# An AdaLN block on one core: when the last batch's rows are made and stored, which columns are cleared, and which engine copies turned rows out of PSUM

## The chip, the cores and the metric

The kernel runs on one core of a Trainium2 chip. The metric is the device time of one execution in microseconds (us). Before the change the median of 3 runs is 275.05 us (274.44 to 276.9).

The five engines run their own instruction lists: TensorE (PE in the rows), VectorE (DVE), ScalarE (ACT), GpSimd (POOL) and SyncE (SP), which here only issues DMAs. Semaphores order them.

## The reference, cut to what matters

```python
# x: 4 batches of 512 rows of 128;  mod = silu(c) @ wmod gives sa, ca, ga, sb, cb, gb per batch
h = layernorm(x) * (1 + ca) + sa
a = layernorm(h, gamma, beta)
q, k = l2norm(a @ w_q), l2norm(a @ w_k)          # 16 heads of 8
v = h @ w_v
m = (0.5 + 0.5 * tanh((q @ k.T - 0.27) * 15)) * gate_q * gate_k
x = x + ga * ((m @ v) @ w_o + b_o)
h = layernorm(x) * (1 + cb) + sb                 # the "second norm"
# experts: 8, each row goes to its best 2 with softmax weights; F = 344
y = sum over the 2 of  w * ((silu(h @ Wg[e]) * (h @ Wu[e])) @ Wd[e])
x = x + gb * y
```

## The kernel before, in words

**Attention.** There are four batches (b = 0 to 3) of 512 rows, and for each 16 steps (s = 0 to 15). A step makes scores for four heads (TensorE, L1460, in two pairs), two tanh of 128x1024 (ScalarE, L819), and one step later the values (TensorE, L1473, eight rows of the trace). TensorE's order in a step is: scores(s), the pieces of other work that a table gives to this step, a filler matmul if the step is in HEAT_STEPS (L1620), values(s-1). The pieces prepare the next batch and finish the one before: the turned (transposed) normed rows of batch b+2 ("h"), its projections ("qkv"), the turned q and k, and for batch b-1 the output projection ("wo"), the turned second norm ("h2T"), the router's logits ("logit") and the rank of each row in its expert ("rank"). All these pieces use one PSUM bank R in turn. `claim` (in TensorE's block) waits until the piece before has been copied out; `by_scalar` tells which of two counters, ScalarE's or VectorE's, says so. VectorE copies the turned rows with `prep_hT` (L948) and `post_h2` (L1083).

**Experts.** Rows are scattered by GpSimd's indirect DMAs into a table in memory ordered by expert (L638, eight DMAs a batch), padded to tiles of 128 by eight DMAs of SyncE (L500), and the 39 tiles (SLOTS) are gathered (L483) and worked through in a loop over j. In it TensorE does up(j) (six matmuls, L1571 to L1576, into PSUM), turn(j-1) (transposes of the hidden rows of tile j-1 and of the input rows of tile j+2, L1592) and down(j-2) (L1605). ScalarE does silu(j), then `turned(j-1)`: copies of both. VectorE does hid(j) (L1368), then x_low(j+2) (L1357), the rounding remainder of the turned input rows that turn(j-1) made, then the part of `last_post` that belongs to j. GpSimd scatters the results y (L719). `expert(j)` reads the tile's expert into a register of TensorE's sequencer ahead of up(j).

**The last batch.** The first 17 tiles (EARLY) need only batches 0 to 2. So the last batch's wo, second norm, logits, choice, ranks, addresses and tile counts are spread over the first iterations of the loop: LAST_X1 = 1, LAST_CENTER = 2, LAST_NORM = 3, LAST_TURN = 4, LAST_LOGIT = 5, LAST_RANK = 7, and `paddr` (L1169), the addresses of the padding rows, at j = 8. SyncE then stores the padding (L500), waits for GpSimd's and its own stores, and loads tile 17. turn(14) needs tile 17.

**The end.** All y rows are read back in eight DMAs of 256 KB (L511, L853), and VectorE does for each batch a sum of the two experts' rows (L1383), the product with gb (L1384) and the sum with x (L1385); SyncE stores the batch.

Of the kernel before, what the change touches and what calls it, by code (L numbers as in the profile page):

```python
# [26 lines left out]
P = 128  # L27
# [10 lines left out]
def adaln_block(nc, x, w_q, w_k, w_v, g_q, g_k, w_o, b_o, gamma, beta, Ws, bs, Wg, Wu, Wd, c, wmod, out):  # L38
# [31 lines left out]
    HEAT_STEPS = ((8, 9, 12, 13, 15), (6, 8, 12, 13), (6, 8, 10, 12, 14), (2, 3, 6, 8, 10, 11, 12, 13, 14, 15))  # L70
# [12 lines left out]
    with ctx:  # L83
# [216 lines left out]
        yo_ready = [sem(f"yo_ready{b}") for b in range(B)]  # L300

# [15 lines left out]
        def y_bank(m):  # L317
            return S[:, SPAIRS - 1, 1 if m < EARLY else m % 2]
# [19 lines left out]
        def by_scalar(key):  # L338
            return key[0] in ("q", "gate", "mod", "weight") or key in (("h", 0), ("h2T", B - 1), *(("qkv", 0, tt) for tt in range(TT)))
# [60 lines left out]
        def bank_number(n):  # L400
            return 1 if n >= LAST else n % len(SPARE) if n < FIRST else 0
# [14 lines left out]
        def _(sp):  # L416
# [95 lines left out]
            for b in range(B):  # L512
                sp.wait_ge(yo_ready[b], 1)
                sp.dma_start(outs[:, b], x1[:, b]).then_inc(out_stored, 16)
            sp.wait_ge(out_stored, 16 * B)
# [3 lines left out]
        def _(pool):  # L519
# [133 lines left out]
            g.memset(hid[:], 0.0)  # L653
            g.memset(h2x[:], 0.0)
# [75 lines left out]
        def _(act):  # L730
# [58 lines left out]

            copy_mods(0, MODS_FIRST)  # L790
# [18 lines left out]
            for b in range(B):  # L809
                more = b + 1 < B  # L810
                for s in range(STEPS):
# [9 lines left out]
                    if s == GATE_STEPS[b]:  # L821
# [12 lines left out]
            for j in range(SLOTS + 1):  # L834
                if j < SLOTS:
# [3 lines left out]
                    a.activation(sg[:, j % 2], S[:, j % 2, 0, 0:F], ACT.Silu).then_inc(silu_ready, 1)  # L839
# [3 lines left out]
                if j == LAST_TURN:  # L843
                    r = full("h2T", B - 1)
                    act.wait_ge(ring_full, USE[("logit", B - 2)] + 1)
                    a.activation(h2T[:].rearrange("p t d -> p (t d)"), r[:], ACT.Copy).then_inc(ring_free_act, 1)
# [9 lines left out]
        def _(dve):  # L856
# [191 lines left out]
            def post_x1(b):  # L1048
# [4 lines left out]
                dve.wait_ge(*freed("wo", b))  # L1053
                stats(x1[:, b], st2, mv2, ve2, var2_ready)
# [22 lines left out]
            def post_h2(b):  # L1077
                r = full("h2T", b)
                if b == 0:
                    dve.wait_ge(s_small, 32)  # L1080
                if b >= 1:
                    dve.wait_ge(ring_full, USE[("logit", b - 1)] + 1)
                v.tensor_copy(h2T[:].rearrange("p t d -> p (t d)"), r[:]).then_inc(ring_free, 1)  # L1083

            def post_logit(b):
# [171 lines left out]
            prep_hT(2)  # L1257
# [5 lines left out]
            for b in range(1, B - 1):  # L1263
# [13 lines left out]
                post_h2(b - 1)  # L1277
# [13 lines left out]
                if b + 2 < B:  # L1291
                    prep_hT(b + 2)
# [17 lines left out]
            post_h2(B - 2)  # L1310
# [52 lines left out]
            for j in range(SLOTS + 2):  # L1363
                if j < SLOTS:
                    dve.wait_ge(silu_ready, j + 1)
                    if j >= 2:
                        dve.wait_ge(turn_done, j + 2)
                    v.scalar_tensor_tensor(hid[:, j % 2, 0:F], sg[:, j % 2], xg[:, j % XRING, D + 1:D + 2],  # L1368
                                           S[:, j % 2, 1, 0:F], ALU.mult, ALU.mult).then_inc(hid_ready, 1)
# [10 lines left out]
            for b in range(B):  # L1380
                y = y12[0][:, TT * b:TT * (b + 1)]
                dve.wait_ge(y_loaded[b], 16 * TOP)
                link(v.tensor_tensor(y, y, y12[1][:, TT * b:TT * (b + 1)], ALU.add))  # L1383
                link(v.tensor_tensor(y, y, mod[:, b, 5].unsqueeze(1).to_broadcast([P, TT, D]), ALU.mult))  # L1384
                v.tensor_tensor(x1[:, b], y, x1[:, b], ALU.add).then_inc(yo_ready[b], 1)  # L1385
# [3 lines left out]
        def _(pe):  # L1389
# [87 lines left out]
            def post(b, part):  # L1477
# [9 lines left out]
                else:  # L1487
                    r = claim("logit", b)
# [72 lines left out]
            def up(j, e):  # L1561
# [3 lines left out]
                G, U = S[:, j % 2, 0, 0:F], S[:, j % 2, 1, 0:F]  # L1565
# [63 lines left out]
            pe.wait_ge(tanh_ready, 2 * B * STEPS - 1)  # L1629
# [4 lines left out]
            for j in range(1, SLOTS + 2):  # L1634
# [7 lines left out]
                if j == 1:  # L1642
                    post(B - 1, 0)
# [35 lines left out]
```

## Time and profile before

| | |
|---|---|
| median of 3 runs | 275.05 us (274.44 to 276.9) |
| profiled execution, its own time | 277.76 us |
| its span | 276.0 us |
| TensorE busy | 239.7 us, 87% |
| TensorE weight loads busy | 139.8 us, 51% |
| VectorE busy | 183.2 us, 66% |
| ScalarE busy | 184.7 us, 67% |
| GpSimd busy | 139.8 us, 51% |

In the rows, PE is a matmul and PEld a weight load; a name such as SPq or ACTq is an engine's own queue of DMAs and waits. The busy time of a line is the union of its instructions. A bracket such as [0.72 <-DVE proj L961] is idle time of the engine just before the row and what ended it; where no releaser was found the row says issue. Some matmul records are missing from the trace: of 24 filler matmuls 13 are there.

### The profile page before, as it was taken

The numbers are of one execution on the slowest core, as the hardware profiler recorded it, in microseconds if no ns is written. First come the engines' busy times: TensorE is split into PE (matmuls) and PEld (weight loads), VectorE is DVE, ScalarE is ACT, GpSimd is POOL, SyncE is SP. The second block draws the span as 40 slices with busy tenths as digits, with TensorE's granted clock in tenths as the row PEclk, the third lists the DMA queues.
The fourth block names the chain that finished last, engine by engine and source line by source line (L and its number), as shares of the span: only waits on it lengthen the run. The fifth ranks groups of instructions, "written<-read, shape, count | busy, mean of one in ns | idle before, by whom it ended". The sixth has DMA issues, their size and how long they took to land.

```text
span 276.0 us, 6035 instructions
## 1 busy us (share of the span) xinstructions
PE 239.7 (87%) x1651; PEld 139.8 (51%) x1663; DVE 183.2 (66%) x654; ACT 184.7 (67%) x317; POOL 139.8 (51%) x183
## 2 busy tenths in 40 slices
PE   2999888999999999999989998898979999999400
PEld 1554223333334223333324236798969999999300
DVE  7888988575888686967387462967933455454256
ACT  2473879998899788999988994555634554554100
POOL 6404655833356344797765275265774444544500
PEclk9999999999999799999999999999998999999855
DMA  4440336034443335114553321211323322101183
GB/s 118 136 109 21 104 91 186 4 97 105 121 139 81 97 106 145 40 35 107 152 146 99 75 82 49 53 58 51 120 79 95 84 79 70 41 29 40 38 328 128
DMA packets 25688, 25.79 MB, mean 93 GB/s; under 512 B 6153, under 2 KB 18505, under 8 KB 25657
## 3 DMA queue, kind: packets, MB, share of 16 engines
q1 hardware_dynamic: 21704, 19.62, 25.9%
q0 software_dynamic: 2272, 4.72, 5.1%
q10 hardware_dynamic: 1680, 1.07, 1.2%
q8 instruction: 15, 0.25, 0.4%
q14 instruction: 17, 0.13, 0.1%
HBM read 10.75 MB, written 6.78 MB: 64 GB/s over the span
## 4 chain that ended last, share of the span: by engine, by line
PE 65%; DVE 13%; issue 7%; ACT 7%; DMA 4%; SPq 3%; POOL 1%; ACTq 0%; POOLq 0%; DVEq 0%
PE AV L1473 18%; PE S L1460 9%; PE S L1605 7%; ACT tanh L819 5%; PE R L1403 3%; PE AV L1592 3%; PE R L1413 3%; PE S L1571 2%; PE R L1592 2%; PE S L1574 2%; PE S L1573 2%; PE S L1572 2%; PE S L1575 2%; PE S L1576 2%; PE AV L1509 1%
## 5 line engine op out<-in xcount | busy, mean ns | idle before, releaser
L819 ACT ACTIVATE tanh<-S 128x1024 f32<-128x1024 f32 x128 | 121.6, 1049 | 13.2 <-PE S L1460 12.9
L1473 PE MATMUL AV<-tanh,gvz 128*32 128x512 f32 x512 | 70.9, 612 | 2.9 <-issue 1.7
L719 POOL DMA_INDIRECT yrows<-proj,qkT x39 | 37.8, 968 | 32.6 <-DVE proj L1377 27.0
L839 ACT ACTIVATE sg<-S 128x344 f32<-128x344 f32 x39 | 17.8, 457 | 37.8 <-PE S L1576 36.9
L1460 PEld LDWEIGHTS S<-QA,KA 32*128 32x128 f32 x256 | 14.1, 183 | 57.1 <-ACT tanh L819 36.3
L1368 DVE SCALAR_TENSOR_TENSOR hid<-sg,qkT,S 128x344 f32<-128x344 f32 x39 | 22.3, 572 | 28.7 <-ACT sg L839 27.9
L638 POOL DMA_INDIRECT xrows<-h2x,addr x32 | 31.8, 993 | 13.1 <-issue 8.0
L1460 PE MATMUL S<-QA,KA 32*128 32x512 f32 x256 | 36.5, 499 | 1.4 <-ACT tanh L819 0.9
L1605 PE MATMUL S<-wd,hidT 128*128 (+1 forms) x234 | 33.2, 279 | 0.0
L1605 PEld LDWEIGHTS S<-wd,hidT 128*128 128x128 f32 (+1 forms) x234 | 29.8, 195 | 0.2 <-issue 0.2
L556 POOL TENSOR_TENSOR rstd<-ve,mhalf 128x4 f32<-128x4 f32 x8 | 8.4, 1049 | 24.5 <-DVE ve L912 24.4
L1473 PEld LDWEIGHTS AV<-tanh,gvz 128*32 128x32 f32 x512 | 11.1, 108 | 17.9 <-issue 10.3
L1571 PE MATMUL S<-wgh,KA 128*128 x39 | 16.2, 415 | 2.0 <-ACT tanh L819 1.0
L786 ACT ACTIVATE hidT<-AV 128x384 f32<-128x384 f32 x20 | 9.8, 490 | 5.4 <-PE AV L1592 5.4
L1592 PE MATMUL AV<-ident,hid 128*128 128x128 f32 x60 | 10.2, 281 | 3.0 <-DMA qkT<-xrows 2.0
L1413 PE MATMUL R<-wproj,room 128*128 128x416 f32 x24 | 11.6, 563 | 1.4 <-DVE proj L961 1.1
L1574 PE MATMUL S<-wul,KA 128*128 x39 | 12.6, 324 | 0.0
L1573 PE MATMUL S<-wuh,KA 128*128 x39 | 12.6, 323 | 0.0
L1572 PE MATMUL S<-wgl,KA 128*128 x39 | 12.6, 323 | 0.0
L1575 PE MATMUL S<-wgh,KA 128*128 x39 | 12.5, 321 | 0.0
L1576 PE MATMUL S<-wuh,KA 128*128 x39 | 12.5, 319 | 0.0
L556 POOL TENSOR_TENSOR rstdh<-ve,mhalf 128x4 f32<-128x4 f32 x4 | 4.1, 1033 | 15.9 <-DVE ve L912 15.9
(234 smaller groups left out, 454.3 us busy)
## 6 DMA issues: line engine op xcount, KB each, us to landing
QA<-qkT SPq DMA_DIRECT2D x60, 64.0 KB
KA<-qkT SPq DMA_DIRECT2D x60, 64.0 KB
qkT<-xrows SPq DMA_DIRECT2D x39, 66.0 KB, 1.8
wraw<-in_L_ffn_Wg SPq DMA_DIRECT2D x8, 172.0 KB, 2.9
wraw<-in_L_ffn_Wu SPq DMA_DIRECT2D x8, 172.0 KB, 2.4
xin<-in_L_attn_x SPq DMA_DIRECT2D x4, 256.0 KB, 6.0
wd<-in_L_ffn_Wd SPq DMA_DIRECT2D x8, 128.0 KB
room<-yrows SPq DMA_DIRECT2D x4, 256.0 KB, 4.4
```

Source lines behind the costliest of these rows:

```text
L638: pool.indirect_dma_start(xrows, bass.IndirectOffsetOnAxis(ap=addr[:, k, n:n + 1], axis=0), h2x[:, b % 2, k, tt], None).then_inc(x_stored[ ...
L719: pool.indirect_dma_start(yrows, bass.IndirectOffsetOnAxis(ap=xg.bitcast(I32)[:, j % XRING, D:D + 1], axis=0), yv[:, j % YRING], None).the ...
L819: a.activation(tanh[:, n % 4], S[:, n % SPAIRS], ACT.Tanh, bias=-THRESHOLD * SHARPNESS, scale=SHARPNESS).then_inc(tanh_ready, 1)
L1368: v.scalar_tensor_tensor(hid[:, j % 2, 0:F], sg[:, j % 2], xg[:, j % XRING, D + 1:D + 2], S[:, j % 2, 1, 0:F], ALU.mult, ALU.mult).then_in ...
L1413: mm(r[:, 0:PROJ], hT[:, tt], wproj[:], start=True, stop=True).then_inc(ring_full, 1)
L1460: last = mm(S[:, n % SPAIRS, u], KA[r0:r0 + 32, i, kt * P:(kt + 1) * P], QA[r0:r0 + 32, i, :], start=True, stop=True)
L1473: last = mm(AV[32 * lane:32 * lane + 32, :], gvz[:, kt, i, lane], tanh[:, n % 4, lane % 2], start=s == 0, stop=s == STEPS - 1)
L1571: mm(G, hi, w(wgh), start=True, stop=False)
L1572: mm(G, hi, w(wgl), start=False, stop=False)
L1573: mm(U, hi, w(wuh), start=True, stop=False)
L1592: last = nc.tensor.transpose(turn_bank(m)[:, k - k0], src, ident[:])
L1605: last = mm(y_bank(j)[:, 0:D], hidT[0:rows, j % 3, k], w, start=k == 0, stop=k == FC - 1)
```

## The change

It has five parts.

1. GpSimd clears only the columns of hid and h2x that are read without being written (128x2x40 and 128x16x2 in place of 128x768 and 128x2112).
2. ScalarE, not VectorE, copies the turned rows of batches 2 and 3 ("h") and the turned second norms of batches 0 to 2 ("h2T"; that of batch 3 it copied already). It does so after the two tanh of the step whose piece it is.
3. HEAT_STEPS: batch 1 gets filler matmuls at steps 6, 8, 10, 11, 13 (before 6, 8, 12, 13), batch 2 at 6, 8, 10, 11, 13 (before 6, 8, 10, 12, 14).
4. The last batch: up(0) writes the PSUM pair whose tanh comes one earlier, so that it waits for one tanh fewer; up banks, the bank of the y rows and the ring bank of the last pieces move accordingly. VectorE adds x1 ahead of x_low(3) and puts the mean and variance behind hid(2). TensorE does h2T, logit and rank between up(j) and turn(j-1), not behind down(j-2). ScalarE copies h2T ahead of turned(3). GpSimd stores the last batch's rows before the scatter of tile 5, not of tile 6.
5. The end: for the last batch TensorE sums the two experts' rows (two float32 matmuls of 512 columns with the identity) into PSUM, VectorE multiplies from there and adds in two halves, and each half has its own store.

```diff
-    HEAT_STEPS = ((8, 9, 12, 13, 15), (6, 8, 12, 13), (6, 8, 10, 12, 14), (2, 3, 6, 8, 10, 11, 12, 13, 14, 15))
+    HEAT_STEPS = ((8, 9, 12, 13, 15), (6, 8, 10, 11, 13), (6, 8, 10, 11, 13), (2, 3, 6, 8, 10, 11, 12, 13, 14, 15))
...
         def y_bank(m):
-            return S[:, SPAIRS - 1, 1 if m < EARLY else m % 2]
+            return S[:, 1, 1 if m < EARLY else m % 2]
+
+        def up_banks(j):
+            return S[:, 2 if j % 2 == 0 else 0]
...
-            return key[0] in ("q", "gate", "mod", "weight") or key in (("h", 0), ("h2T", B - 1), *(("qkv", 0, tt) for tt in range(TT)))
+            return key[0] in ("q", "gate", "mod", "weight") or key[0] == "h2T" or key in (("h", 0), *(("h", b) for b in range(2, B)), *(("qkv", 0, tt) for tt in range(TT)))
...
-            return 1 if n >= LAST else n % len(SPARE) if n < FIRST else 0
+            return 3 if n >= LAST else n % len(SPARE) if n < FIRST else 0
...
-            g.memset(hid[:], 0.0)
-            g.memset(h2x[:], 0.0)
+            g.memset(hid[:, :, F:FC * P], 0.0)
+            g.memset(h2x[:, :, :, :, D + 2:ROW], 0.0)
...
-                if j == LAST_RANK - 1:
+                if j == LAST_RANK - 2:
                     store_rows(B - 1, 0, TOP * TT)
                 scatter(j)
...
+            def turned_rows(b):
+                r = full("h2T", b)
...
+                a.activation(h2T[:].rearrange("p t d -> p (t d)"), r[:], ACT.Copy).then_inc(ring_free_act, 1)
...
+                    if b >= 1 and s == H2T_STEPS[b]:
+                        turned_rows(b - 1)
+                    if b + 2 < B and s == H_STEP:
+                        r = full("h", b + 2)
+                        act.wait_ge(ring_full, USE[("qkv", b + 1, TT - 1)] + 1)
+                        a.activation(hT.rearrange("p t d -> p (t d)"), r[:], ACT.Copy).then_inc(ring_free_act, 1)
...
+                if j == LAST_TURN:
+                    turned_rows(B - 1)
                 turned(j - 1)
...
             def last_post(j):
                 if j == LAST_X1:
-                    post_x1(B - 1)
+                    raw_stats(x1[:, B - 1], st2)
                 if j == LAST_CENTER:
+                    moments(st2, mv2, ve2, var2_ready)
                     post_center(B - 1)
...
+                if j == LAST_X1:
+                    post_sum(B - 1)
                 if j + 2 < SLOTS:
                     x_low(j + 2)
...
+                else:
+                    dve.wait_ge(y_summed, 1)
+                    total = S[:, 0, 0].rearrange("p (t d) -> p t d", d=D)
+                    link(v.tensor_tensor(y, total, gb.to_broadcast([P, TT, D]), ALU.mult))
+                    for h in range(2):
+                        t = slice(h * TT // 2, (h + 1) * TT // 2)
+                        v.tensor_tensor(x1[:, b, t], y[:, t], x1[:, b, t], ALU.add).then_inc(yo_ready[b], 1)
...
-            pe.wait_ge(tanh_ready, 2 * B * STEPS - 1)
+            pe.wait_ge(tanh_ready, 2 * B * STEPS - 2)
...
                     up(j, es[j])
-                if j == 1:
+                if j == LAST_X1:
                     post(B - 1, 0)
+                if j == LAST_TURN:
+                    post(B - 1, 1)
+                if j == LAST_LOGIT:
+                    post(B - 1, 2)
+                if j == LAST_RANK:
+                    rank(B - 1)
                 if j <= SLOTS:
                     turn(j - 1)
...
+            for k in range(TOP):
+                if k == 0:
+                    pe.wait_ge(y_loaded[B - 1], 16 * TOP)
+                last = mm(S[:, 0, 0], ident[:], y12[k][:, TT * (B - 1):TT * B].rearrange("p t d -> p (t d)"),
+                          start=k == 0, stop=k == TOP - 1)
+            last.then_inc(y_summed, 1)
```

The order of instructions moves at these places.

TensorE, iteration j = 7 of the expert loop, before: the three rank matmuls (L1500 to L1503) stand behind down(5), right ahead of the register load of up(8).

```order
L1576 MATMUL S<-wuh,KA 128x344
L1592 MATMUL AV<-ident,hid 128x128 x3
L1592 MATMUL AV<-ident,qkT 128x128
L1605 ISA
L1605 MATMUL S<-wd,hidT 128x128
L1605 ISA
L1605 MATMUL S<-wd,hidT 128x128
L1605 ISA
L1605 MATMUL S<-wd,hidT 128x128
L1500 MATMUL S<-before,onesq 128x32
L1501 MATMUL S<-pick,tri 128x32
L1503 MATMUL S<-before,onesq 128x8
```

The same place in the change: they stand right behind up(7), and turn(6) and down(5) stand behind them.

```order
L1603 MATMUL S<-wuh,KA 128x344
L1527 MATMUL S<-before,onesq 128x32
L1528 MATMUL S<-pick,tri 128x32
L1530 MATMUL S<-before,onesq 128x8
L1619 MATMUL AV<-ident,hid 128x128 x3
L1619 MATMUL AV<-ident,qkT 128x128
L1632 ISA
L1632 MATMUL S<-wd,hidT 128x128
L1632 ISA
L1632 MATMUL S<-wd,hidT 128x128
L1632 ISA
L1632 MATMUL S<-wd,hidT 128x128
```

So a wait of the rank matmuls for VectorE's counts now holds turn(6) and down(5) back too.

ScalarE, from the turned k of batch 1 to the turned q of batch 2 and on to step 15 of batch 1, in the change (before, the rows room<-R and h2T<-R are not there, and the tanh around them stand in one run):

```order
L835 ACTIVATE tanh<-S 128x1024 x8
L847 ACTIVATE room<-R 128x512
L835 ACTIVATE tanh<-S 128x1024 x14
L841 ACTIVATE GQT<-R 128x512
L835 ACTIVATE tanh<-S 128x1024 x4
L804 ACTIVATE h2T<-R 128x512
L835 ACTIVATE tanh<-S 128x1024 x2
L756 ACTIVATE gt<-dots 128x128
L770 ACTIVATE qkT<-R 128x512
L835 ACTIVATE tanh<-S 128x1024 x2
L770 ACTIVATE qkT<-R 128x512
L835 ACTIVATE tanh<-S 128x1024 x10
```

A copy of 128x512 has come between tanh at these places; the copy of batch 3's "h" follows the last row shown, two tanh ahead of the th<-dl of step 15.

## Rows read from the trace of the kernel before

**Rows 1.** The page's head and TensorE's clock in 40 slices of 6.9 us, in tenths.
```profile
span 276.0 us, 6035 instructions
...
PEclk9999999999999799999999999999998999999855
```
**Rows 2.** Busy time by window: length, PE, PEld, DVE, ACT, POOL, clock, DMA share, GB/s.
```profile
113.00:132.00 19.00, 17.94 (x139) 6.69 (x138) 14.11 (x56) 18.09 (x24) 15.20 (x22) 1.00 0.26 72
```
**Rows 3.** Timeline, three engines near 33 us and one later row: start, busy, engine, line.
```profile
32.37 1.86 POOL L654 MEMSET h2x<- 128x2112 f32 x1
33.18 2.25 DVE L893 TENSOR_SCALAR fT<-mod 128x512 f32<-128x512 f32 x1
36.82 0.96 PE L1413 MATMUL R<-wproj,room 128*128 128x416 f32 x2 [0.72 <-DVE proj L961]
...
197.15 0.42 DVE L893 TENSOR_SCALAR gqe<-mod 128x512 f32<-128x512 f32 x1
```
**Rows 4.** Timeline of ScalarE, batch 1, steps 8 and 9.
```profile
82.63 0.60 ACT L762 ACTIVATE qkT<-R 128x512 fp32r<-128x512 f32 x1 [0.17 <-PE R L1403]
83.13 1.94 ACT L819 ACTIVATE tanh<-S 128x1024 f32<-128x1024 f32 x2
```
**Rows 5.** Timeline, steps 13 of batch 1 to 1 of batch 2.
```profile
93.20 5.84 ACT L819 ACTIVATE tanh<-S 128x1024 f32<-128x1024 f32 x6 [1.20 <-PE S L1460]
...
95.73 0.69 DVE L948 COPY room<-R 128x512 f32<-128x512 f32 x1 [2.04 <-PE R L1403]
...
97.00 0.19 PE L1500 MATMUL R<-before,onesq 128*128 128x32 bf16 x1
...
101.46 0.96 PE L1413 MATMUL R<-wproj,room 128*128 128x416 f32 x2 [0.39 <-DVE proj L961]
```
**Rows 6.** Busy time by window, first and last of two slow-clock stretches.
```profile
90.00:91.00 1.00, 0.53 (x8) 0.26 (x9) 1.00 (x3) 0.94 (x2) 1.00 (x4) 0.50 0.21 49
...
93.00:94.00 1.00, 1.00 (x10) 0.26 (x9) 0.58 (x4) 0.80 (x1) 0.00 (x0) 0.80 0.38 107
...
206.00:207.00 1.00, 0.96 (x5) 0.99 (x6) 0.00 (x0) 0.00 (x0) 0.91 (x1) 0.52 0.54 133
...
209.00:210.00 1.00, 1.00 (x7) 0.99 (x7) 0.00 (x0) 0.08 (x1) 0.96 (x1) 0.77 0.22 58
```
**Rows 7.** Timeline of the last batch's work in the expert loop, TensorE and VectorE.
```profile
167.06 0.42 PE L1571 MATMUL S<-wgh,KA 128*128 x1 [0.95 <-ACT tanh L819]
...
172.72 0.68 DVE L1051 TENSOR_TENSOR xin<-S,xb 128x512 f32<-128x512 f32 x1
...
185.68 0.49 PE L1592 MATMUL AV<-ident,hid 128*128 128x128 f32 x3
...
186.55 0.16 DVE L1118 TENSOR_TENSOR before<-before,pick 128x8 bf16<-128x8 bf16 x1
...
187.24 0.28 DVE L1357 TENSOR_TENSOR KA<-AV,KA 128x128 fp32r<-128x128 f32 x1
187.44 0.18 DVE L1131 TENSOR_TENSOR slot<-S,ebase 128x32 f32<-128x32 f32 x1
...
187.82 0.42 PE L1571 MATMUL S<-wgh,KA 128*128 x1 [0.74 <-DVE KA L1357]
...
190.40 0.15 DVE L1169 TENSOR_TENSOR paddr<-count,ebase 128x8 int32<-128x8 f32 x1
```
**Rows 8.** The chain of waits, its DMA step; then TensorE's timeline behind it.
```profile
199.41 3.75 DMA xrows<-pads
...
206.04 0.87 PE L1592 MATMUL AV<-ident,hid 128*128 128x128 f32 x3 [2.05 <-DMA qkT<-xrows]
```
**Rows 9.** The end: chain (a price), window of the last loads, VectorE's timeline.
```profile
16.94 2.58 PE S L1515 x8
...
269.00:270.00 1.00, 0.00 (x0) 0.00 (x0) 1.00 (x2) 0.00 (x0) 0.00 (x0) 0.50 0.41 156
...
271.44 0.68 DVE L1383 TENSOR_TENSOR room<-room,gvz 128x512 f32<-128x512 f32 x1
```

More of the change, by code:

```diff
@@ L300, in adaln_block @@
         yo_ready = [sem(f"yo_ready{b}") for b in range(B)]
+        y_summed = sem("y_summed")
         TURNS = range(-3, SLOTS)
@@ L511, in _ @@
                 sp.dma_start(y12[0][:, TT * b:TT * (b + 1)], yr_v[b, 0]).then_inc(y_loaded[b], 16)
-            for b in range(B):
+            for b in range(B - 1):
                 sp.wait_ge(yo_ready[b], 1)
                 sp.dma_start(outs[:, b], x1[:, b]).then_inc(out_stored, 16)
-            sp.wait_ge(out_stored, 16 * B)
+            for h in range(2):
+                t = slice(h * TT // 2, (h + 1) * TT // 2)
+                sp.wait_ge(yo_ready[B - 1], h + 1)
+                sp.dma_start(outs[:, B - 1, t], x1[:, B - 1, t]).then_inc(out_stored, 16)
+            sp.wait_ge(out_stored, 16 * (B + 1))
         @block.gpsimd
@@ L842, in _ @@
                     turn_w(B - 1)
[L843 to L846, printed above, removed]
                 if 2 <= j < SCALAR_EVICTS + 2:
@@ L1053, in post_x1 @@
                 dve.wait_ge(*freed("wo", b))
+            def post_x1(b):
+                post_sum(b)
                 stats(x1[:, b], st2, mv2, ve2, var2_ready)
@@ L1075, in post_norm, with post_logit @@
                 last.then_inc(h2_ready, 1)
-            def post_h2(b):
-                r = full("h2T", b)
+            def post_logit(b):
                 if b == 0:
                     dve.wait_ge(s_small, 32)
[L1081 to L1085, printed above, removed]
                 r = full("logit", b)
@@ L1256, in _ @@
             weights(3)
-            prep_hT(2)
             norms_h_stats(2)
@@ L1381, in _ @@
                 y = y12[0][:, TT * b:TT * (b + 1)]
[L1382 to L1385, printed above, removed]
+                gb = mod[:, b, 5].unsqueeze(1)
+                if b < B - 1:
+                    dve.wait_ge(y_loaded[b], 16 * TOP)
+                    link(v.tensor_tensor(y, y, y12[1][:, TT * b:TT * (b + 1)], ALU.add))
+                    link(v.tensor_tensor(y, y, gb.to_broadcast([P, TT, D]), ALU.mult))
+                    v.tensor_tensor(x1[:, b], y, x1[:, b], ALU.add).then_inc(yo_ready[b], 1)
+                else:
+                    dve.wait_ge(y_summed, 1)
+                    total = S[:, 0, 0].rearrange("p (t d) -> p t d", d=D)
+                    link(v.tensor_tensor(y, total, gb.to_broadcast([P, TT, D]), ALU.mult))
+                    for h in range(2):
+                        t = slice(h * TT // 2, (h + 1) * TT // 2)
+                        v.tensor_tensor(x1[:, b, t], y[:, t], x1[:, b, t], ALU.add).then_inc(yo_ready[b], 1)
         @block.tensor
@@ L1487, in post @@
                 else:
+                    if b == 0:
+                        pe.wait_ge(s_small, 32)
                     r = claim("logit", b)
```

21 lines of the change are left out of this document (8 added, 13 removed).

## The prediction

> **What bounds the kernel now.** I read the page first (span 276.0 us, the clock in slices [rows 1]), then the chain of waits, then the timelines of the stretches that the change touches. Three stretches follow each other. In attention, up to 167 us, TensorE and ScalarE hold each other: in one window ScalarE is busy 18.09 of 19.00 us and TensorE 17.94, VectorE 14.11 [rows 2]; the reader is to see that VectorE has slack there and ScalarE hardly any. In the expert loop TensorE runs without a gap except where the last batch comes late: tile 17 can only be loaded when the padding is stored, the last padding store takes 3.75 us to land, and TensorE stands for 2.05 us until 206.04 [rows 8]. Its clock has then fallen to half: the four windows from 206 to 210 us read 0.52, 0.50, 0.50 and 0.77 [rows 6], which is 1.7 us of full clock lost. So the end of the loop is set by the moment at which `paddr` is made (190.40 [rows 7]), through eight stores and the landing, and not by TensorE's sum of work. At the end VectorE's twelve operations are the chain.
>
> **1. Narrower clears: -1.0 us.** The 128x2112 clear runs from 32.37 for 1.86 us, and VectorE's L893 beside it takes 2.25 us, where the same shape takes 0.42 us at 197.15 [rows 3]. VectorE is late by up to 1.83 us, and TensorE's third projection of batch 1 waits 0.72 us for it at 36.82 [rows 3]; the fourth comes a little later still. Both clears shrink to 80 and 32 columns, so the clear of pads moves ahead of L893 and disturbs nothing that I can see on the path. I take 0.72 plus about 0.3 for the fourth. ScalarE, VectorE and GpSimd all follow this chain here, so it carries on. Bounds: nothing (pads now meets another operation) and 1.8 (all of VectorE's delay).
> The Trainium skill, "SBUF — State Buffer", section "SBUF: two separate sides", calls the port pair that VectorE and GpSimd share an exclusive lock, the loser waiting for the whole instruction. By it, VectorE's wait is as long as what is left of the clears, which for pads, kept at its width, would still be due if the two meet; L893's row (2.25 against 0.42) agrees with blocking.
>
> **2. ScalarE's five copies: +1.0 us.** A 128x512 copy on ScalarE is busy 0.60 us and puts the next tanh off by 0.50 (82.63 to 83.13 [rows 4]); on VectorE it was 0.69 [rows 5]. Three cases. (a) "h" of batch 2 and h2T of batch 2 fall where ScalarE soon waits for TensorE: 0. (b) h2T of batches 0 and 1, at step 7, fall into a run of tanh that TensorE follows; the 0.17 us for which ScalarE waits before the turned q [rows 4] takes up part: 0.3 each. (c) "h" of batch 3: before, VectorE copied it at 95.73; the rank matmul of step 15, which needs the same PSUM bank, ran at 97.00 without waiting [rows 5]. Now it waits for ScalarE, which copies only behind the fourth of the six tanh that start at 93.20, some 0.97 us apart, so at about 97.1, until 97.7; values(14) stand behind it on TensorE, which is 0.7 late. VectorE's wait chain there already cost TensorE 0.39 us at 101.46 [rows 5], and that absorbs some: 0.4. Sum 1.0. Bounds: 0 (all in slack) and 5 x 0.50 = 2.5. VectorE's 5 x 0.69 us are worth nothing, since no step of TensorE waits for it there but the one just named.
> The Trainium skill, "Perfetto Trace Analysis", section "Optimizing Scalar/DVE Operations", would move such work to ScalarE if VectorE is saturated. It isn't in the row above; by that rule all five copies cost in full, and the sum of this part would be 2.5 instead of 1.0.
>
> **3. Filler matmuls: +0.3 us, and one slow-clock stretch gone: -1.3 us.** Batch 1 gets one more, at the step of the logits, where ScalarE has been waiting for TensorE; batch 2's only move. A filler is 0.3 us of TensorE (bounds 0 and 0.3). From 90 to 93 us the clock is at 0.50 and in the next window at 0.80 [rows 6]: 1.7 us of full clock, of which I count 1.3, since ScalarE's tanh would have bounded those steps before the last 0.4 was used. Batch 2, whose list had step 10, shows no such stretch in the same steps; batch 1, whose list had none from 9 to 11, does. The change gives batch 1 the same list. I take the stretch as gone (bounds: 0 and 1.7), with little confidence, and give the other case below.
>
> **4. The last batch: -0.8 us.** up(0) waits for one tanh fewer: it waited 0.95 us at 167.06 [rows 7], and starts that much sooner. VectorE's x1 (172.72 [rows 7]) comes some 2 us sooner, because it no longer stands behind x_low(3). But most of this is not passed on. TensorE, in order, now stops at h2T until the second norm is there: laid out by hand from x1 on, VectorE is through statistics, hid(2), centring, hid(3) and norm at about 177.0, and TensorE through up(4) at about 176.0, an estimate of 1.0 us. Later it stops at rank. VectorE takes the ranks behind x_low(9), which needs turn(6); turn(6) started at 185.68, x_low(9) at 187.24, the ranks at 187.44, and the counts were ready at 186.71, the end of the row of 186.55 [rows 7]. In the change the counts come 0.95 sooner, at 185.8, the rank matmuls run then, and turn(6) behind them at 185.95 instead of 185.68: x_low(9) at 187.2 to 187.5, and the ranks no sooner than before. What does gain is up(8): before, it started 0.74 us late at 187.82, since the register load stood right behind the rank wait [rows 7]. Now turn(6) and down(5) cover that load and up(8) starts at about 187.05; hid(8) and `paddr` behind it come 0.8 sooner, at 189.6. The padding chain keeps its length, TensorE reaches turn(14) also 0.8 sooner, so the stop of 2.05 us and the slow clock stay. The rows' store starts no sooner, as it follows the addresses and not the scatter of tile 5; the chain of waits names the padding as what came last [rows 8], and I take the store to stay ahead of it. Bounds: 0 and -2.1 (x1's whole gain).
>
> **5. The end: +1.0 us.** Before, the last batch's sum starts at 271.44 and its product 0.72 later, at 272.16 [rows 9]. The last load lands at about 269.5: in the window from 269 the DMAs are busy for 0.41 us more [rows 9]. TensorE then sums in two matmuls of 512 columns. Four float32 matmuls of 384 columns take 2.58 us at full clock [rows 9], 0.645 each, so 512 take 0.86 and two 1.72. But TensorE is idle there, and the window shows its granted clock at 0.50, the lower level (1.2 GHz): 3.44 us. The sum is there at about 273.1, the product can start at 273.2 instead of 272.16: +1.0. Halving the last add and store changes the order, not the sum of VectorE's time, and the last store is half as large (-0.1, which I spend on the semaphore). Bounds: -0.7 (the sum is there before VectorE wants it, as at full clock) and +1.3.
>
> **Sum.** -1.0 + 1.0 + 0.3 - 1.3 - 0.8 + 1.0 = -0.8 us against the profiled execution: a span of 275.2 us, and 276.96 instead of 277.76 us. As a ratio 0.997, so 274.3 us against the median of 275.05. The profiled execution lies 1% above that median; I assume that the parts weigh the same in both.
>
> **Rivals.**
> A. *The sooner last batch works* (0.22). If TensorE's order lets the counts and `paddr` come 2 us or more sooner than turn(14) wants tile 17, the stop and the slow clock behind it go: another 2.05 + 1.7 = 3.7 us, and 270.6. For it: everything of the last batch is issued sooner, and only 2 us are missing. Against it: x_low stands between on VectorE, and TensorE's arrival moves sooner too.
> B. *The slow-clock stretch of batch 1 stays, or moves* (0.21). Then -1.3 falls away: 275.6. For it: TensorE was busy up to 90 us and the clock fell all the same [rows 6], so the filler's place may not decide it.
> C. *Slower: TensorE's new stops cost it the clock in the last batch* (0.12). It now stops for about 1.0 us at h2T and for about 1.1 us at rank. A stop of 0.95 us left the clock at full [rows 7], one of 2.05 us did not [rows 8]; the point from which it decides lies between. If each is followed by a stretch such as that of 206 us, 2 x 1.7 = 3.4 us are added ahead of `paddr`, the gain of part 4 is lost, and the time is 277.9 or more.
> D. *The parts do not do what they should* (0.05): neither the clears nor the fillers touch the path, part 1 and part 3 give 0, 276.3.
>
> **Chances.** The forecast has 0.40, and its own range from the bounds is 272.5 to 276. A measurement of this kernel can tell about 1% from no change, 2.75 us, so faster means below 272.3 and slower above 277.8. Faster: nearly all of A and the low end of the forecast, 0.27. Slower: C, 0.12. The rest, 0.61, is within 1%. The range leaves out the lower part of A and most of C: 270.9 to 277.2.
>
> **What would show it.** Part 1: L893 near 0.42 us, no wait at the third projection. Part 2: the rank matmul of step 15 of batch 1 starts behind ScalarE's copy, with a wait of about 0.6 us; tanh behind the h2T copies 0.50 later. Part 3: the windows from 84 to 96 us all at 1.00. Part 4: TensorE waits of about 1 us ahead of the h2T transposes and of the rank matmuls, none ahead of up(8), `paddr` some 23.5 us after up(0) (before 23.3), since only 0.8 of the 0.95 arrives, and the stop at turn(14) still near 2 us. Part 5: two slow matmuls near 269.5 and VectorE waiting for them. The forecast is wrong if the stop at turn(14) is gone, or if the last batch's product starts right behind the third batch's last add.

## The result, and the profile after

The changed kernel is slower. Its median is 280.54 us (279.07 to 281.71, 4 runs), that of the kernel before, in runs beside it, 274.76 us (4 runs); the ratio is 1.0172 with a 95% interval of [1.0125, 1.0218]. In ten later runs of it the ratio was 1.0095 [1.0055, 1.0134]. Executions more than 1.5% above the fastest of their kernel are left out of every ratio here, on both sides. So the change costs between 1 and 2%, some 3 to 5 us; the forecast was 274.3 us with an upper end of 277.2.

The page of the profiled execution (279.07 us) answers [rows 1]:

```profile
span 277.3 us, 6061 instructions
...
PEclk9999999999999999999999999999988999999855
```

The dip of slice 14 is gone, and yet the span is 1.3 us longer. TensorE's and VectorE's timelines, each row with its wait in brackets, show where time went. First the clears, which answer [rows 3]:

```profile
31.70 0.98 POOL L630 MEMSET pads<- 128x1056 f32 x1
33.03 0.41 DVE L913 TENSOR_SCALAR fT<-mod 128x512 f32<-128x512 f32 x1
```

VectorE's operation is back at 0.41 us, TensorE's third projection of batch 1 no longer waits (it starts at 35.87), and the first output projection starts at 66.22 instead of 67.07 us. Then batch 1, which answers [rows 4, 5]: TensorE's two waits, and ahead of the first of them VectorE's gate operations with the products that GpSimd does at the same time:

```profile
81.90 0.92 POOL L571 TENSOR_TENSOR wgl<-wraw,wgh 128x344 fp32r<-128x344 f32 x1
82.14 0.72 DVE L1047 TENSOR_SCALAR gate<-gt 128x64 f32<-128x64 f32 x1 [1.14 <-ACT gt L756]
82.78 1.29 POOL L626 TENSOR_TENSOR xb<-xin,gab 128x512 f32<-128x512 f32 x1
82.79 1.33 DVE L1048 TENSOR_SCALAR gate<-gt 128x64 f32<-128x64 f32 x1
84.86 0.63 PE L1428 MATMUL R<-ident,proj 128*128 128x128 f32 x4 [0.61 <-DVE qkT L1024]
96.65 0.19 PE L1527 MATMUL R<-before,onesq 128*128 128x32 bf16 x1 [0.65 <-ACT room L847]
```

The wait of 0.65 us at the rank matmul was forecast; the one of 0.61 us was not. Then the last batch, which answers [rows 7, 8], from TensorE's and VectorE's timelines:

```profile
176.85 0.66 PE L1428 MATMUL S<-ident,h2x 128*128 128x128 f32 x4 [0.70 <-DVE h2x L1096]
185.68 0.18 PE L1527 MATMUL S<-before,onesq 128*128 128x32 bf16 x1 [1.01 <-DVE before L1135]
187.48 0.18 DVE L1148 TENSOR_TENSOR slot<-S,ebase 128x32 f32<-128x32 f32 x1
189.88 0.16 DVE L1186 TENSOR_TENSOR paddr<-count,ebase 128x8 int32<-128x8 f32 x1
205.50 0.52 PE L1619 MATMUL AV<-ident,hid 128*128 128x128 f32 x3 [1.92 <-DMA qkT<-xrows]
```

TensorE has the two new stops of the forecast, of 0.70 and 1.01 us, and `paddr` is only 0.52 us sooner than at 190.40 [rows 7]. What lands last is no longer the padding but the rows that GpSimd stores (the first of its eight stores starts at 189.45, before the change at 189.42), as the chain of waits has it:

```profile
198.90 3.74 DMA xrows<-h2x,addr
```

Last the end, which answers [rows 9]: a window (length, TensorE, its weight load, VectorE, ScalarE, GpSimd, clock, DMA share, GB/s) and the timeline.

```profile
270.00:271.00 1.00, 1.00 (x2) 0.49 (x2) 0.96 (x2) 0.00 (x0) 0.00 (x0) 0.50 0.68 262
```
```profile
269.68 2.08 PE L1687 MATMUL S<-room,ident 128*128 128x512 f32 x2 [11.47 <-DMA gvz<-yrows]
273.50 0.69 DVE L1407 TENSOR_TENSOR room<-S,mod 128x512 f32<-128x512 f32 x1 [2.12 <-PE S L1687]
```

The sum takes 3.8 us (269.68 to 273.50) at the clock's lower level, and VectorE waits 2.12 us for it.

### The profile page after: what moved, and what is told of

It reads as the page before. It is cut to its first block, busy times and chain, and to the rows that moved or that the text cites. A ratio compares the mean times of both kernels' runs of the same rounds, so it can differ in the third digit from the quotient of the medians.

```text
span 277.3 us, 6061 instructions
## 1 busy us (share of the span) xinstructions
PE 246.1 (89%) x1668; PEld 141.2 (51%) x1668; DVE 180.9 (65%) x649; ACT 186.8 (67%) x322; POOL 137.7 (50%) x183
## 3 DMA queue, kind: packets, MB, share of 16 engines
q10 hardware_dynamic: 1680, 1.07, 1.3%
## 4 chain that ended last, share of the span: by engine, by line
PE 67%; DVE 9%; ACT 7%; issue 7%; DMA 5%; POOL 3%; ACTq 1%; SPq 0%; DVEq 0%; POOLq 0%
PE AV L1498 17%; PE S L1485 8%; PE S L1632 7%; ACT tanh L835 5%; PE R L1438 4%; PE AV L1619 3%; POOL xrows L646 3%; DMA gvz<-yrows 2%; PE R L1619 2%; PE R L1428 2%; PE S L1598 2%; PE AV L1647 2%; PE S L1603 2%; PE S L1601 2%; PE S L1600 2%
## 5 line engine op out<-in xcount | busy, mean ns | idle before, releaser
L1485 PEld LDWEIGHTS S<-QA,KA 32*128 32x128 f32 x256 | 14.9, 182 | 56.5 <-ACT tanh L835 32.3
L1485 PE MATMUL S<-QA,KA 32*128 32x512 f32 x256 | 37.6, 495 | 1.2 <-ACT tanh L835 0.7
L564 POOL TENSOR_TENSOR rstd<-ve,mhalf 128x4 f32<-128x4 f32 x8 | 8.4, 1054 | 24.0 <-DVE ve L932 23.9
L589 POOL TENSOR_TENSOR sq<-proj 128x512 f32<-128x512 f32 x6 | 6.5, 1076 | 13.7 <-DVE proj L981 13.7
L1687 PE MATMUL S<-room,ident 128*128 128x512 f32 x2 | 2.1, 1142 | 11.5 <-DMA gvz<-yrows 11.5
```

The lines of the kernel that those rows point to most:

```text
L1485: last = mm(S[:, n % SPAIRS, u], KA[r0:r0 + 32, i, kt * P:(kt + 1) * P], QA[r0:r0 + 32, i, :], start=True, stop=True)
```

## The experiments

There were eighteen runs. Each is of the changed kernel with parts taken back, unless said otherwise. The ratio is to the kernel before on the same chip, with its 95% interval. Single executions of one kernel spread by 2 to 6.5 us, so a ratio of ten or twelve runs tells no less than 0.3 to 0.5%, some 1 us, and one of four runs no less than 0.6 to 1%; differences between the kernels below that are read from stretches between fixed points of the traces.

| run | what differs | ratio, interval |
|---|---|---|
| e_before | the kernel before, once more | 1.002 [0.9967, 1.0073] |
| e_after | the changed kernel | 1.0095 [1.0055, 1.0134] |
| e_heat_old | fillers' places as before | 1.0068 [1.002, 1.0116] |
| e_tail_old | end as before | 1.007 [1.0028, 1.0112] |
| e_copies_old | five copies on VectorE | 1.0064 [1.0023, 1.0105] |
| e_gate_first | GpSimd waits for the gates | 1.0145 [1.0082, 1.0209] |
| e_h3_old | one copy on VectorE | 1.0172 [1.0075, 1.0269] |
| e_tail_warm | fillers ahead of the last sum | 1.0167 [1.0086, 1.0248] |
| e_last_pe_old | TensorE's old order, last batch | 1.0079 [1.004, 1.0117] |
| e_mended | the last four together | 1.0009 [0.9979, 1.0039] |
| e_mid_new_last | only clears and last batch changed | 1.002 [0.998, 1.006] |
| e_clears_up0 | only clears and first tile | 0.9969 [0.9933, 1.0005] |
| e_clears_only | only clears | 0.997 [0.9935, 1.0006] |
| e_pe_order_old | as e_mid_new_last, TensorE's old order | 0.9979 [0.9932, 1.0027] |
| e_best_again | the same kernel again | 0.9993 [0.9957, 1.003] |
| e_best_fillers | that, fillers at the new places | 0.9895 [0.9849, 0.9941] |
| e_best_tail | e_clears_up0 with new end and fillers ahead of its sum | 0.9994 [0.9945, 1.0043] |
| e_best | e_pe_order_old with that end | 0.9932 [0.9894, 0.997] |

(Of e_gate_first, e_h3_old and e_tail_warm there were four runs each, of e_best_fillers six, of e_copies_old seven, of the others ten or twelve.)

**Both kernels again.**

> The kernel before, unedited, for a second profiled execution. Theory 1 (the profiled execution of before, 277.76 us, was an untypical one, with a slow-clock stretch near 90 us that its usual executions at 274.5 us lack): time 274 to 275 us, span near 272.8, and no window between 84 and 96 us below 0.9 in granted clock. Theory 2 (the stretch near 90 us is always there and the usual executions are shorter elsewhere): the stretch is there again.

> The changed kernel, unedited, for a second profiled execution. Its profiled execution took 279.07 us, the other three 280.2 to 281.7. Theory 1 (the usual executions have one or two slow-clock stretches more, some 1.3 us each): mean clock 0.95 to 0.96, time about 280.5, and the profile shows a stretch at 0.5 that the first one did not have. Theory 2 (the difference is the work itself, not the clock): the same stretches as in the first profile and about 279.

The kernel before repeats within its interval, but its second trace differs from the first. A slow-clock stretch is here a run of windows of 1 us whose granted clock is 0.50 or close to it; added up over its windows, each loses 1.7 us of full clock. The windows near 90 and near 206 us, slow in [rows 6], are at full clock:

```profile
90.00:91.00 1.00, 0.82 (x8) 0.16 (x8) 1.00 (x5) 1.00 (x2) 1.00 (x3) 1.00 0.08 18
...
208.00:209.00 1.00, 1.00 (x9) 1.00 (x8) 0.71 (x3) 0.25 (x2) 0.00 (x0) 1.00 0.48 133
```

So a slow-clock stretch is not a fixed part of this kernel: one execution had two, the next none before 257 us. Over all twenty traces they lie at 26 to 35 (nine traces, in two of them of double length), 88 to 94 (four) and 203 to 212 us (nine), each in some executions only. The profiled execution on which the forecast's sum was made had two of them. The changed kernel's second one (280.38 us) lacks the stretch of the first near 206 us and has one of double length from 26 us on. With two traces of each kernel the stretches between fixed points can be compared (us):

| stretch | before | changed |
|---|---|---|
| start to 1st output projection | 67.07, 66.96 | 66.22 (68.25 with a slow stretch) |
| 1st to 2nd | 35.21 (36.72 slow) | 36.79, 36.78 |
| 2nd to 3rd | 32.53, 32.53 | 33.14, 33.15 |
| 3rd to first tile | 30.74, 30.71 | 29.84, 29.85 |
| first tile to `paddr` | 23.34, 23.52 | 23.89, 24.04 |
| `paddr` to TensorE's going on (turn(14)) | 15.64, 15.52 | 15.62, 15.97 |
| going on to the end's first sum | 58.59 (59.23 slow) | 58.39 (59.63 slow) |
| end: first sum to VectorE's last | 8.30, 8.31 | 9.86, 9.92 |

The changed kernel loses 1.6 and 0.6 us in the two middle stretches, 0.4 to 0.7 at `paddr`, 1.6 at the end, and gains 0.8 and 0.9 at the clears and the first tile: +2.5 to +2.8 us, near the 2.6 of the ratio 1.0095. The stretch from TensorE's going on to the first sum shows no loss of its own (58.39 against 58.59 us where no slow stretch lies in it), and that from `paddr` to the going on differs by 0 to 0.45.

**The fillers.**

```
-    HEAT_STEPS = (..., (6, 8, 10, 11, 13), (6, 8, 10, 11, 13), ...
+    HEAT_STEPS = (..., (6, 8, 12, 13), (6, 8, 10, 12, 14), ...
```

> The changed kernel with the filler table of before. Theory 1 (the moved fillers in batches 1 and 2 cost the clock, or stand in TensorE's way): 2 to 3 us below the changed kernel, 278. Theory 2 (as predicted: the moved fillers keep the clock up in batch 1): 1 us slower than the changed kernel, 281.5. Theory 3 (no effect): within 0.7 us of it.

The two middle stretches are 36.53 and 32.90 us: the fillers cost 0.26 and 0.25 us in a trace. The ratio, 1.0068, can't be told from e_after's, and no slow stretch came near 90 us in the old places either. But see e_best_fillers below.

**The five copies.** They go back to VectorE, at the places in its program that they had:

> The changed kernel with the five copies given back to VectorE, all else as changed. Theory M (mis-sized part 2): on ScalarE the copies cost about 2 us between the first and the last second norm, of which 0.65 is the rank matmul of batch 1 waiting for its PSUM bank, 0.6 is TensorE waiting for the turned k (VectorE's gate operations meet GpSimd's products), and the rest ScalarE's own delay. Then this kernel takes 279.1 - 2.0 = 277.1 us on the average of its runs, the stretch from the first to the second output projection is about 35.3 to 35.5 us instead of 36.8, and VectorE's second gate operation takes 0.18 us again. Rival (the prediction's sum): they cost 1.0 us, 278.1. Rival R2 (the longer stretch is the filler of batch 1): no difference, 279.

The stretches are 35.45 and 32.77 us, 1.34 and 0.38 less than as changed; with the fillers' 0.51 that is the whole loss of the middle. VectorE's second gate operation is 0.18 us again. The copies cost 1.7 us in the trace, not 1.0; the ratio, 1.0064, lies below e_after's, but within its interval. Two more kernels take the 1.34 apart.

```
+            pool.wait_ge(gate_ready, 3)     # GpSimd, batch 2; 4 for batch 3
             weights(5)
```

> The changed kernel, where GpSimd waits for VectorE's gate operations before it starts the weight difference and the residual product of that batch (batches 2 and 3), so that the two engines no longer work at once there. Theory M: the gate operations take 0.34 and 0.18 us again instead of 0.72 and 1.33, TensorE's wait of 0.61 us for the turned k is gone, the stretch between the first two output projections is 36.2 us instead of 36.8, and the time about 278.5. Rival: the gate operations are long because of ScalarE's turn at gt, not GpSimd, and stay long: 279.1 or, with GpSimd later, more.

```profile
82.74 0.20 DVE L1049 TENSOR_SCALAR gate<-gt 128x64 f32<-128x64 f32 x1 [1.14 <-ACT gt L758]
82.85 0.19 DVE L1050 TENSOR_SCALAR gate<-gt 128x64 f32<-128x64 f32 x1
```

The gate operations still wait 1.14 us for ScalarE, but are short, TensorE's wait of 0.61 us is gone, and the first middle stretch is 36.14 us, 0.65 less. ScalarE's turn is not what made them long. In the changed kernel ScalarE starts `gt` 15.48 us behind the first output projection, in e_before 15.05, since its copy stands ahead of it. GpSimd's first product doesn't move with it (15.68 us behind in both). So VectorE's gate work, 0.52 us in e_before, now meets GpSimd's products of 0.92 and 1.29 us and takes 2.05. It took 2.03 to 2.05 us in each of the seven traces with the copy of h2T on ScalarE and without this wait, and 0.50 to 0.52 us in each of the eleven with the copy on VectorE. The four runs' ratio, 1.0145, does not show the gain; what is shown is the stretch.
The Trainium skill, "SBUF — State Buffer", section "SBUF: two separate sides", has VectorE and GpSimd share a port pair as an exclusive lock, so that the loser waits for a whole instruction. The changed kernel's rows agree: VectorE's two gate operations end at 82.86 and 84.12, GpSimd's two products at 82.82 and 84.07.

> The changed kernel with one of the five copies, batch 3's first norm, back on VectorE. Theory M: it alone makes TensorE's rank matmul of batch 1 wait (0.65 us), so the stretch between the first two output projections is 36.1 us instead of 36.8, and the time 278.4. Rival (VectorE is now late at the same place, and the copy only changes engines): the rank matmul waits for VectorE, and the stretch stays at 36.8.

The rank matmul does not wait, as theory M has it; but TensorE now waits 0.28 us at a projection, and the stretch is 36.34 us, 0.45 less rather than 0.65. Four runs show none of it in the ratio. With the 0.65 of e_gate_first that is 1.10 of the 1.34 us; e_mended, which has both, reads 35.72 us, 1.07 less. The other 0.24, and the 0.38 of batch 2, were not taken apart.

**The last batch.** Three kernels with the middle and the end as before:

```
                 if j == LAST_X1:
                     post(B - 1, 0)
-                if j == LAST_TURN: post(B - 1, 1)
-                if j == LAST_LOGIT: post(B - 1, 2)
-                if j == LAST_RANK: rank(B - 1)
                 if j <= SLOTS: turn(j - 1)
                 ...
                 if j >= 2: down(j - 2, es[j - 2])
+                (these three here: e_pe_order_old and e_clears_up0)
```

> The changed kernel with the copies, the fillers and the end as before: what is left of the change is the narrower clears and all of the sooner last batch. Theory M: before 276.1, clears -1.0, last batch -0.5: 274.6 us. Rival L (TensorE's two new stops and the new order of the last batch cost as much as the sooner start gives): 275.1 to 275.5.

> As the last one, but with the last batch's operations in the old order too: what is left is the narrower clears and the first tile's matmuls, which start one tanh sooner in other banks. The first tile starts about 2.0 us sooner than in the kernel before (1.0 from the clears, 0.95 from the tanh). Theory L (the padding addresses hang on turn and x_low of tile 6 or on the counts, not on x1): all of it reaches the padding addresses and the end, 276.1 - 1.9 = 274.2 us. Rival M (the order of x1 is what gains in the last batch): 275.0, slower than the kernel with the new order by 0.4 or more.

> As the kernel with the narrower clears and the whole sooner last batch (276.4 us), but TensorE alone has its old order in the last batch: the turned second norm, the logits and the ranks follow a tile's turn and down matmuls again instead of standing ahead of them. VectorE, ScalarE and GpSimd keep the new order. Theory P (TensorE's new stops hold up turn and down, and with them VectorE's x_low and the padding addresses): TensorE does not stop at the second norm, ranks and addresses come 0.5 us or more sooner after the first tile (20.9 and 23.3 us instead of 21.5 and 23.9), and the time is 275 or below. Rival V (VectorE's new order of x1 and x_low is what costs): as slow as 276.4.

| us after the first tile | rank matmul | ranks (`slot`) | `paddr` |
|---|---|---|---|
| all as before (e_before) | | 20.41 | 23.52 |
| e_clears_up0, old order | | 20.42 | 23.53 |
| e_mid_new_last, new order | 19.71 | 21.50 | 23.87 |
| e_pe_order_old, TensorE old, VectorE new | 19.15 | 19.73 | 22.68 |

e_clears_up0 has, besides, the old order of VectorE, ScalarE and GpSimd; its first output projection starts at 66.19 us, and up to there the clears are all in which it differs from the kernel before (67.07 and 66.96). Timelines of TensorE and VectorE, e_mid_new_last first, then e_pe_order_old:

```profile
183.24 0.18 PE L1527 MATMUL S<-before,onesq 128*128 128x32 bf16 x1 [1.01 <-DVE before L1131]
185.03 0.18 DVE L1144 TENSOR_TENSOR slot<-S,ebase 128x32 f32<-128x32 f32 x1
```
```profile
182.58 0.18 PE L1527 MATMUL S<-before,onesq 128*128 128x32 bf16 x1
183.16 0.18 DVE L1144 TENSOR_TENSOR slot<-S,ebase 128x32 f32<-128x32 f32 x1
```

With the new order TensorE stands 1.01 us for the counts with turn(6) behind it; VectorE takes the ranks only behind x_low(9), which needs turn(6): 1.8 us after the matmul. With TensorE's old order turn(6) is done first, TensorE does not stop there, and the ranks follow in 0.6 us. Theory P holds: the new order of VectorE, with ScalarE's and GpSimd's, is a gain of 0.85 us at `paddr`, and TensorE's takes away 1.2 (by a second trace of e_pe_order_old's kernel, 22.82 us, 0.7 and 1.05). Rival V falls for `paddr`. In the time of the whole the three (1.002, 0.9969, 0.9979) can't be told apart by their intervals. In seven of the nine traces with TensorE's new order the chain of waits leads to tile 17 through a row store, in none with the old one. In the changed kernel itself:

> The changed kernel with TensorE's old order in the last batch (as in the run before, but beside the changed copies, fillers and end). Theory P: TensorE's new stops hold up its turn and down matmuls and the padding addresses; the addresses come 22.7 us after the first tile instead of 23.9, and the time is 1.1 to 1.4 us less than the changed kernel's 3.0 over the kernel before: 1.6 to 1.9 us over it. Rival (the 1.4 us came from other executions' clocks): still 2.7 to 3.0 over it.

`paddr` comes 22.84 us after the first tile instead of 23.89. The ratio is 1.0079, so some of it, at most, is seen: between theory and rival.

> The kernel before with the two narrower clears and nothing else of the change. Theory: the 1.0 us by which everything behind the third projection of batch 1 moves in the trace reaches the end: 1.0 us under the kernel before, in every marker from the first output projection (66.2) to the last sum. Rival: it is used up at the first output projection, whose time hangs on tanh, or later at the stop for the padding rows: within 0.3 us of the kernel before.

This trace has a slow-clock stretch of double length from 27 us on, so its first output projection (68.31 us) shows no gain; the stretches behind it are as before (35.21 and 32.53 us). The ratio, 0.997 [0.9935, 1.0006], suits a gain of 0.8 us and does not exclude none. The gain in the trace is shown by e_clears_up0 above.

**The end.** First as before, then as changed, but with fillers ahead of the sum:

```
+            for n, fillers in ((None, 28), (1, 3), (2, 3)):
+                if n is not None: pe.wait_ge(y_loaded[n], 16 * TOP)
+                for _ in range(fillers):
+                    mm(AV[:], zeros[:], warm[:], start=True, stop=True)
             for k in range(TOP):
```

> The changed kernel with the end of before: VectorE sums the last batch and stores it whole. From the two traces the new end costs 1.3 us between the loop's end and the last product plus what the later loads cost, 1.8 in all: theory 1 expects 1.5 to 2.0 us below the changed kernel, 278.7. Theory 2 (the end hides behind the loads): no difference.

> The changed kernel with filler matmuls (128x512, bf16, into a PSUM bank that nobody reads any more) on TensorE between the last tile and the last batch's sum: 28 at once, three when the second batch's rows are there and three when the third's are. Theory H (the sum takes 3.80 us because TensorE's granted clock is 0.50 there after its idle time): the clock stays at 1.00 to the sum, the four matmul records take 1.9 us instead of 3.8, VectorE's product follows its last add of the third batch at once, 0.7 us sooner than in the kernel before (relative to the first sum), and the time is 279.1 - 1.9 = 277.2 us. Rival (the sum is long whatever the clock, as four records of 512 columns): the records stay at 0.95 us each and the time at 279 or above.

> The kernel with the narrower clears and the sooner first tile alone (274.8 us), and besides it the new end with the fillers. Theory H: 274.8 - 0.7 (the last batch's first sum is gone from VectorE's chain) - 0.1 (half the last store) = 274.0 us. Rival: the sum stays slow, 275.6 or more.

With the old end the stretch from the first sum to VectorE's last operation is 8.31 us (8.29 to 8.31 in all nine traces that have it), with the new one 9.86 and 9.92; over seven traces with the new end and no fillers it is 9.48 to 9.92, so +1.2 to +1.6, the second largest loss. The ratio, 1.007, lies below e_after's within its interval. With fillers it depends on whether they kept the clock. The second float32 matmul of the sum (two records), in e_best_tail first, then in e_best (below), whose end is the same:

```profile
266.59 1.02 PE L1693 MATMUL S<-gvz,ident 128*128 128x512 f32 x2
```
```profile
269.88 1.92 PE L1696 MATMUL S<-gvz,ident 128*128 128x512 f32 x2
```

In e_best_tail the granted clock is 1.00 in every window of the sum, the sum takes 2.0 us, VectorE's product follows its last add at once, and the stretch is 7.64 us, 0.67 less than before. In e_best's trace the clock reads 0.50 there in spite of the fillers, the sum takes 3.6 us, VectorE waits 2.01 and the stretch is 9.75. Between them lies e_tail_warm: 0.50 in the window from 269, 0.84 and 1.00 in the next two, 2.2 us, a wait of 0.41 and a stretch of 8.15. So theory H is right about the price, which is the clock, and its rival falls; that the fillers keep the clock up is true of some executions only. In the time of the whole 1.0167 and 0.9994 show no gain, with four runs of the one and a spread of 4.7 us in the other. Why not stays open.

**Together.**

> The changed kernel with its four costs mended one by one and the rest as changed: batch 3's copy on VectorE (-0.45), GpSimd behind the gates (-0.65), TensorE's old order in the last batch (-1.2), fillers ahead of the sum (-1.7). Theory: 3.0 - 4.0 = 1.0 us under the kernel before. Rival (the copies cost in full wherever ScalarE is the bound): 0.3 to 0.5 us over it.

> Narrower clears, first tile in other banks, VectorE's, ScalarE's and GpSimd's new order and TensorE's old one in the last batch, copies and fillers as before, and the new end with filler matmuls ahead of its sum. Theory (all found causes add): -1.1 as the same kernel with the old end, and -0.7 for an end whose sum doesn't hold VectorE: 1.8 us under the kernel before. Rival: the end gives nothing in the time of the whole, as its one run so far had it: 1.1 under.

> The kernel of e_pe_order_old once more, with more runs. If its gain is real, 1.1 to 1.7 us under the kernel before, and an interval of the ratio that ends below 1. Rival: the gain was that chip's, and it is within 0.5 us of the kernel before, like the clears alone.

> The same with the filler matmuls at their new places. Theory S (the new places keep the clock up in batch 1's steps 9 to 12, in the one execution of three in which it falls): costs 0.25 us for the added filler and gives 1.7/3 = 0.57 on the average: 0.3 us faster than e_best_again, and no execution with the stretch near 90 us. Rival R (the stretches fall where they like): 0.25 us slower, with the same scatter.

The four mended costs bring the changed kernel from 1.0095 or more to 1.0009 [0.9979, 1.0039]: level with the kernel before. That is 2.4 us better, most of the surplus, but not the 4.0 us of the traces' sum. e_pe_order_old is, over its 22 runs (0.9979 and 0.9993), not shown to be faster; theory there falls to its rival. e_best's ratio (0.9932) has it faster by 0.3 to 1.1%, but counts eight of its twelve runs; by the medians of all runs it is 275.24 against 276.35 us, 0.4%, and they reach from 271.59 to 278.06. e_best_fillers (0.9895, 0.6 to 1.5%, all six runs, median 272.27 us against 275.84) beats both kernels most clearly.

The last result speaks against my reading of e_heat_old: in clean stretches its fillers cost 0.24 and 0.23 us, and yet it runs 1% faster than e_best_again on the same chip, whose trace has slow-clock stretches near 27 and 88 us where its own has none. Of ten traces with the old places four have a stretch near 90 us, of ten with the new places none. That favours theory S, but the copies divide the traces nearly the same way: all four are among the nine with old places and the copies on VectorE, and of the new places only two traces have the copies there. And the gain (0.98%, 2.7 us) is nine times the 0.3 us that S expects, from six runs, while in the changed kernel the same places gained nothing. So the fillers' worth is open, and with it a part of what separates e_best_fillers from the rest.

## Why the forecast was wrong, step by step

**Base: failed.** The sum was made against one profiled execution and carried over as a ratio. That execution held two slow-clock stretches that other executions of the same kernel lack. Against it the changed kernel's profiled execution is 1.3 us longer (279.07 against 277.76); the stretch near 90 us did go from the one to the other, but the median of 275.05 hardly held it.

**1, clears: right.** -0.75 to -0.85 us at the first output projection in traces, forecast -1.0; the operation of L893 is back at 0.41 us and the wait at the third projection is gone.

**2, copies: mechanism partly right, size wrong.** +1.7 instead of +1.0 us (with the fillers +2.2). The rank matmul waited 0.65 us as told. Missed was the step from (b): ScalarE's copy shifts `gt` by 0.43 us against GpSimd, VectorE's gates go from 0.52 to 2.05 us, and TensorE waits 0.61 us. That VectorE's saved time is worth nothing was right; what VectorE would meet when its input comes later was not looked at. All five copies in full, the upper bound, would have been 2.5; the measured 1.7 lies between.

**3, fillers: +0.3 a little low (+0.5: the moved ones of batch 2 cost 0.25 us too), -1.3 without basis.** This is the step that turned the sign: without it the sum is +0.5. Six of ten traces with the old places have no stretch near 90 us. Rival B named this, at a price of 275.6.

**4, the last batch: mechanism right, size wrong.** Ranks no sooner (187.48 against 187.44), both stops there (0.70 and 1.01 us), up(8) without a wait (187.30), the stop at turn(14) still 1.92 us: all as told. But `paddr` came 23.9 to 24.0 us after the first tile, not 23.5, so the gain was 0.2 to 0.5 and not 0.8 us. I took the row stores to stay ahead of the padding; they became the chain's last (198.90, landing for 3.74 us), though TensorE still went on 0.54 us sooner, as much as `paddr` had gained. The late `paddr` comes of TensorE's order, as e_pe_order_old shows.

**5, the end: mechanism right, size wrong.** +1.55 instead of +1.0 us. The lower clock was right; the load landed at 269.64 us, and the four matmul records (two to a float32 matmul) took 3.8 us, not 3.44. The other 0.2 are the first sum, which came 0.14 us sooner than before, and the halved last add, 0.76 instead of 0.69 us. Over seven traces the price is 1.2 to 1.6.

**Rivals.** C had the sign but not the mechanism (and its own terms, 3.4 and the lost 0.8, add up to 278.5, not 277.9): behind the new stops of 0.70 and 1.01 us no trace shows a slow window; the clock fell, where it did, behind the stop at turn(14). In A nothing went: the stop stayed.

Put right, the sum is -0.85 + 1.7 + 0.5 - 0.3 + 1.55 = +2.6 us against an average execution of the kernel before, which is what e_after's ratio gives; the first four runs' 1.0172 is above it, and why isn't shown. Three of those four executions had a mean granted clock of 0.952 to 0.959, and nine of the ten later ones 0.960 or more, which suits more slow-clock stretches in the four; three of them have no trace.

## What to carry to other kernels

Before a slow-clock stretch becomes a term of a sum, look at a second execution: if it is not there, it belongs to the execution and not to the kernel, and a change can't be credited with its going. When work moves to another engine, follow what that engine hands over later, and ask with which operations of a third engine the receiver will then coincide. In an in-order engine a wait placed ahead of work that others need costs more than its own length; put the waiting step behind the work.

## What the runs showed of the hardware that I had not expected

A stop of 2 us is not always followed by the lower clock. In sixteen of the twenty traces TensorE stopped at turn(14) for 1.87 to 2.38 us; behind nine of these stops (1.87 to 2.38) a slow-clock stretch followed, behind seven (1.93 to 2.32) none. Behind the four shorter ones (0.58 to 1.57) there was none. The prediction took one case for the rule.

A store's landing time is far from fixed: the last padding store, the same 8 from the same queue, landed in 3.75 us before, and in 3.51, 3.37, 2.29, 1.82 and 1.57 us in other kernels' traces, and TensorE's stop behind it was shorter with the short ones, 0.58 us instead of 2.05. The chain of waits of e_best_again shows a short one:

```profile
197.82 1.82 DMA xrows<-pads
```

The twelve executions of e_best_again fell into two groups, five at 273.5 to 273.9 and seven at 275.7 to 276.5 us; whether landings or slow-clock stretches part them wasn't tried.
